# A decoder layer whose last stage is split into a context part on padded tiles and a feed-forward part on full tiles

## What was changed

The last stage becomes two loops. The first does z, gating, y and the second norm on the 19 padded tiles and scatters the rows of x2 to DRAM in a compact order (cpos, computed in the sort and carried with the row as its column 513). The second loads 16 full tiles of x2 and does u, e, d, the third norm and the store. The x1 buffers are a ring of three, the x2 buffers a ring of two; the gate is sigmoid(z) and z squared, both by ScalarE, and one product on VectorE.

```diff
+            for c in range(2):
+                sp.dma_start(sorted_rows.rearrange("(t p) r -> p t r", p=P)[:, :, D + c:D + c + 1], ...
...
+            def load_x1(t):
+                i, k = number(t, 3), place_in(t, 3)
+                if later(i - 2):
+                    hold(sp, sp_passed, x1_free, i - 2)
...
+                sp.dma_start(x1_ring[k], src).then_inc(x1_loaded[k], 16)
+            def load_x2(t):
+                j, k = number(t, 2), place_in(t, 2)
+                if later(j - 1):
+                    hold(sp, sp_passed, e_read, j - 1)
+                hold(sp, sp_passed, x2_scattered, 16 * (j + E))
...
+                sp.dma_start(x2_ring[k], src).then_inc(x2_loaded[k], 16)
...
+            def x1_transposes(t):
+                i, k = number(t, 3), place_in(t, 3)
+                pe.wait_ge(x1_loaded[k], 16 * turn(t, 3) + 16)
...
+            def z_part(t):
+                i = number(t, 3)
+                e = expert_of(t)
+                pe.wait_ge(xt_read, i + 1)
...
# TensorE
+            def x_slot(r, m):
+                z_part((r, m))
+                x1_transposes((r, m + 1))
+                y_part((r, m - 1))
+                gu_transposes((r, m))
# TensorE
+            def f_slot(r, m):
+                e_part((r, m), 0)
+                hid_transposes((r, m))
+                e_part((r, m), 1)
+                x2_transposes((r, m + 1))
+                d_part((r, m))
+                u_part((r, m + 1))
...
                 act.activation(silu, ringA[0][:], ACT.Sigmoid).then_inc(sig_done, 1)
+                act.activation(sq, ringA[0][:], ACT.Square).then_inc(z_read, 1)
...
# ScalarE
+            def x_slot(r, m):
+                z_out((r, m))
+                x_tile_hi(number((r, m), 3) + 1, x1T_hi)
+                g_tile_hi(number((r, m), 3), guT_hi)
...
# GpSimd
+            def x2_out_rows(t):
...
+                pool.indirect_dma_start(x2_rows, bass.IndirectOffsetOnAxis(ap=place_ring[:, k:k + 1], axis=0), x2_out[k], None,
+                                        bounds_check=NTOK - 1, oob_is_err=False).then_inc(x2_scattered, 16)
...
+                link(dve.memset(first_c, 0.0))
+                for e in range(1, E):
+                    link(dve.tensor_tensor(first_c[:, e:e + 1], first_c[:, e - 1:e], total[:, e - 1:e], ALU.add))
+                link(dve.tensor_tensor(base, first_c, earlier, ALU.add))
+                for e in range(E):
+                    link(dve.scalar_tensor_tensor(need[:, e, :], run[:, e, :], base[:, e:e + 1], onehot[:, e, :], ALU.add, ALU.mult))
+                link(dve.tensor_reduce(place_f, need.rearrange("p e t -> p t e"), AX.X, ALU.add))
+                link(dve.tensor_scalar(cpos[:], place_f, -1.0, None, ALU.add))
...
+            def gated(t):
+                i = number(t, 3)
+                dve.wait_ge(z_read, i + 1)
+                dve.tensor_tensor(gu, silu, sq, ALU.mult).then_inc(gu_done, 1)
+            def second_sum(t):
+                i, k = number(t, 3), place_in(t, 3)
+                dve.wait_ge(y_done, i + 1)
...
+                dve.tensor_tensor(ybuf[:], num[:], x1_ring[k][:, 0:D], ALU.add).then_inc(y_read, 1)
...
+                dve.tensor_copy(x2_out[k][:, D:D + 1], x1_ring[k][:, D:D + 1])
+                dve.tensor_copy(place_ring[:, k:k + 1], x1_ring[k][:, D + 1:D + 2]).then_inc(x1_free, 1)
...
# VectorE
+            def x_slot(r, m, scale):
+                i = number((r, m), 3)
+                gated((r, m))
+                x_tile_lo(i + 1, x1T_hi, x1T_lo)
+                if scale:
+                    second_scale((r, m - 2))
+                g_tile_lo(i, guT_hi, guT_lo)
+                if not isinstance(i, int) or i > 0:
+                    second_sum((r, m - 1))
```

More of the change, by code:

```diff
@@ L99, in decoder_layer @@
     sorted_v = sorted_rows.rearrange("(t p) r -> t p r", p=P)
+    x2_rows = nc.dram_tensor("x2_rows", [NTOK, D + 1], F32).ap()
+    x2_v = x2_rows.rearrange("(t p) r -> t p r", p=P)
+    sorted_3 = sorted_rows[0:SORTED // 3 * 3 * P, :].rearrange("(t q p) r -> t q p r", p=P, q=3)
+    x2_2 = x2_rows.rearrange("(t q p) r -> t q p r", p=P, q=2)
     with ExitStack() as stack:
@@ L176, in decoder_layer @@
         sort = sb("sort", [P, 24, NTILE])
-        gu, x2, silu, hid = rope[:, 0, 0, 0, :], rope[:, 0, 0, 1, :], rope[:, 0, 1, 0, :], rope[:, 0, 1, 1, :]
+        gu, sq, silu, hid = rope[:, 0, 0, 0, :], rope[:, 0, 0, 1, :], rope[:, 0, 1, 0, :], rope[:, 0, 1, 1, :]
+        x1_ring = [rows[:, k, 0:D + 2] for k in range(3)]
+        obuf = rows[:, 3, 0:D]
+        vv_flat = vv[:].rearrange("p a t d -> p (a t d)")
+        x2_out = [vv_flat[:, k * (D + 1):(k + 1) * (D + 1)] for k in range(3)]
         probsB_flat = probsB[:].rearrange("p h s -> p (h s)")
-        x1_in = probsB_flat[:, 0:ROW]
-        x1_res = probsB_flat[:, ROW:2 * ROW]
+        x2_ring = [probsB_flat[:, k * (D + 1):(k + 1) * (D + 1)] for k in range(2)]
         acc = rden[:]
-        obuf = vv[:, 0, 0:2, :].rearrange("p t d -> p (t d)")
         lg = sb("lg", [P, GATES])
@@ L188, in decoder_layer @@
         gate = sb("gate", [P, 1])
-        id_next = sb("id_next", [P, 1], I32)
-        id_keep = sb("id_keep", [P, 1], I32)
-        id_now = sb("id_now", [P, 1], I32)
+        id_ring = sb("id_ring", [P, 2], I32)
+        place_ring = sb("place_ring", [P, 3], I32)
+        cpos = sb("cpos", [P, NTILE])
+        stat3 = sb("stat3", [P, 6])
+        var3 = sb("var3", [P, 1])
+        rstd3 = sb("rstd3", [P, 1])
         mv3 = sb("mv3", [P, 2])
@@ L237, in decoder_layer @@
         we_hi_set, we_lo_set = sem("we_hi_set"), sem("we_lo_set")
[L238 to L241, removed]
+        x1_loaded, x1_free = [sem(f"x1_loaded{k}") for k in range(3)], sem("x1_free")
+        xt_done, xt_hi, xt_read = sem("xt_done"), sem("xt_hi"), sem("xt_read")
+        gt_done, gt_hi, gt_read = sem("gt_done"), sem("gt_hi"), sem("gt_read")
+        z_done, sig_done, z_read, gu_done = sem("z_done"), sem("sig_done"), sem("z_read"), sem("gu_done")
+        y_done, y_read = sem("y_done"), sem("y_read")
+        ln2_step, ln2_var, ln2_rstd = sem("ln2_step"), sem("ln2_var"), sem("ln2_rstd")
+        x2_ready, x2_scattered = sem("x2_ready"), sem("x2_scattered")
+        x2_loaded = [sem(f"x2_loaded{k}") for k in range(2)]
         u_done, relu_done = sem("u_done"), sem("relu_done")
@@ L363, in max_units, with number, place_in, turn @@
             return [m for m in range(JM) if MAX_UNIT[m] == u]
+        def number(t, ring):
+            return ring * t[0] + t[1]
+        def place_in(t, ring):
+            return t[1] % ring
+        def turn(t, ring):
+            return t[0] + t[1] // ring
+        def later(value):
+            return not isinstance(value, int) or value > 0
         block = stack.enter_context(nc.Block())
@@ L443, in _ @@
             sp.wait_ge(scattered, 16 * NTILE)
[L444 to L452, removed]
+            def load_x1(t):
+                i, k = number(t, 3), place_in(t, 3)
+                if later(i - 2):
+                    hold(sp, sp_passed, x1_free, i - 2)
+                src = sorted_v[i, :, 0:D + 2] if isinstance(i, int) else sorted_3[bass.ds(t[0], 1), t[1], :, 0:D + 2].rearrange("o p r -> (o p) r")
+                sp.dma_start(x1_ring[k], src).then_inc(x1_loaded[k], 16)
[4 more added lines that the diff above has]
+                hold(sp, sp_passed, x2_scattered, 16 * (j + E))
+                src = x2_v[j, :, :] if isinstance(j, int) else x2_2[bass.ds(t[0], 1), t[1], :, :].rearrange("o p r -> (o p) r")
+                sp.dma_start(x2_ring[k], src).then_inc(x2_loaded[k], 16)
+            for i in range(3):
+                load_x1((0, i))
+            with sp.Fori(1, SORTED // 3) as r:
+                for m in range(3):
+                    load_x1((r, m))
+            load_x1((0, SORTED - 1))
+            for j in range(2):
+                load_x2((0, j))
+            with sp.Fori(1, NTILE // 2) as r:
+                for m in range(2):
+                    load_x2((r, m))
+            sp.wait_ge(out_stored, 16 * NTILE)
         @block.tensor
@@ L671, in _, with expert_of @@
             z_bank, u_bank, y_bank, d_bank = ringA[0], ringA[1], num, den
[L673 to L682, removed]
+            def expert_of(t):
+                return pe.value_load(tile_expert[0:1, bass.ds(number(t, 3), 1)], min_val=0, max_val=E - 1)
             def times(o, l_hi, l_lo, rhs):
@@ L690, in selected @@
                 return lambda k: (ctx_hi[:, e, k, :], ctx_lo[:, e, k, :])
[L692 to L695, removed]
-                times(z_bank[:], x1T_hi, x1T_lo, selected(e)).then_inc(z_done, 1)
-            def y_part(i, e, n):
-                pe.wait_ge(t_read, n + 1)
-                if not isinstance(i, int):
+            def x1_transposes(t):
+                i, k = number(t, 3), place_in(t, 3)
+                pe.wait_ge(x1_loaded[k], 16 * turn(t, 3) + 16)
+                if later(i):
+                    pe.wait_ge(xt_read, i)
```

(299 more changed lines are left out.)

97 lines of the change are left out of this document (14 added, 83 removed).

## What the kernel has to compute

```python
x = _layernorm(x + attention(x))                       # 4 x 512 tokens, D = 512
# context: Wg = Wu = Wd = ctx, expert = min(id // 6250, 3)
g = silu(x @ ctx[e].T); u = x @ ctx[e].T; y = (g * u) @ ctx[e].T   # the ctx[e] of the token
x = _layernorm(x + y)
# feed-forward, router over 8 gates, all sharing one W_expert
top2, _ = top_k(x @ W_gate.T, 2)
rw = softmax(top2)
out = relu(x @ W_up.T) @ W_down.T + sum(rw) * (x @ W_expert)
x = _layernorm(x + out)
```

## The kernel as it stood

| what | value |
|---|---|
| median of 3 runs | 808.37 us (805.52 to 808.49) |
| the profiled execution | 810.1 us, span 808.1 us |
| PE busy | 726.1 us (90%) |
| PEld (weight loads, beside PE) | 557.4 us (69%) |
| DVE busy | 507.7 us (63%) |
| ACT busy | 301.2 us (37%) |
| POOL busy | 221.8 us (27%) |

### One profiled run, no edit

The page is one execution under the profiler, slowest core; times in us unless marked ns, Lnnn a source line. Parts: engine busy times, 40 slices in busy tenths (PEclk is TensorE's granted clock), DMA queues, the critical chain, the costliest instruction groups (busy, mean ns, idle before and its releaser), DMA issues.

```text
span 808.1 us, 14421 instructions
## 1 busy us (share of the span) xinstructions
PE 726.1 (90%) x4404; PEld 557.4 (69%) x4405; DVE 507.7 (63%) x1349; ACT 301.2 (37%) x599; POOL 221.8 (27%) x280
## 2 busy tenths in 40 slices
PE   4769989999999999999988746999999999999994
PEld 3646656677666776656654534888888888888883
DVE  3777886666866677566776542466566666656663
ACT  3514455525545246443466411222222222222220
POOL 0504333326333362343422240011111111111111
PEclk9959999999999999999999986999999999999999
DMA  8568453304543044420457110101010110110100
GB/s 244 154 183 222 118 132 79 80 0 132 152 108 78 0 131 128 133 57 21 131 134 254 56 66 13 27 24 38 15 37 26 39 39 26 39 39 26 38 27 3
DMA packets 41332, 65.69 MB, mean 81 GB/s; under 512 B 11207, under 2 KB 13255, under 8 KB 41296
## 3 DMA queue, kind: packets, MB, share of 16 engines
q1 hardware_dynamic: 36768, 56.85, 26.4%
q0 software_dynamic: 2800, 8.43, 2.8%
q10 hardware_dynamic: 1728, 0.01, 0.1%
HBM read 26.43 MB, written 14.46 MB: 51 GB/s over the span
## 4 chain that ended last, share of the span: by engine, by line
PE 74%; DVE 9%; issue 6%; POOL 4%; ACT 3%; DMA 3%; SPq 0%; POOLq 0%; DVEq 0%; ACTq 0%
PE A L459 12%; PE A L460 11%; PE A L461 11%; PE B L678 4%; PE num L564 4%; PE B L529 4%; PE C L551 4%; PE den L564 3%; PE num L459 2%; PE num L461 2%; PE num L460 2%; POOL rope L932 2%; PE C L461 2%; PE C L459 2%; PE C L460 2%
## 5 line engine op out<-in xcount | busy, mean ns | idle before, releaser
L459 PE MATMUL A<-arena 128*128 128x512 f32 (+2 forms) x472 | 179.6, 380 | 7.8 <-DVE arena L1301 2.9
L460 PE MATMUL A<-arena 128*128 128x512 f32 (+2 forms) x472 | 173.8, 368 | 0.0
L461 PE MATMUL A<-arena 128*128 128x512 f32 (+2 forms) x472 | 173.6, 368 | 0.0
L1077 DVE CUSTOM_DVE_ANT_0 B<-B,cst 128x128 f32<-128x128 f32 (+3 forms) x256 | 122.8, 509 | 79.4 <-PE B L529 74.8
L459 PEld LDWEIGHTS A<-arena 128*128 128x128 f32 x472 | 91.7, 194 | 28.3 <-issue 7.5
L1301 DVE TENSOR_TENSOR arena<-B,arena 128x512 fp32r<-128x512 f32 x77 | 53.0, 688 | 80.0 <-ACT arena L882 80.0
L796 ACT ACTIVATE probsA<-C 128x512 f32<-128x512 f32 (+1 forms) x128 | 62.6, 494 | 105.0 <-PE C L551 104.4
L461 PEld LDWEIGHTS A<-arena 128*128 128x128 f32 x472 | 90.9, 193 | 14.8
L460 PEld LDWEIGHTS A<-arena 128*128 128x128 f32 x472 | 91.6, 194 | 12.3
L551 PE MATMUL C<-arena 128*128 128x256 f32 (+2 forms) x256 | 91.0, 364 | 5.9 <-ACT probsB L796 3.0
L529 PE MATMUL B<-arena 96*128 96x256 f32 (+2 forms) x256 | 82.0, 365 | 14.9 <-DVE mx L1077 9.7
(11 more groups left out here) (154 smaller groups left out, 1321.7 us busy)
## 6 DMA issues: line engine op xcount, KB each, us to landing
arena<-rope SPq DMA_DIRECT2D x192, 128.0 KB, 2.5
probsB<-sorted_rows SPq DMA_DIRECT2D x20, 256.5 KB, 2.6
sorted_rows<-ybuf SPq DMA_DIRECT2D x20, 256.0 KB, 4.0
x_in<-in_x_dram SPq DMA_DIRECT2D x4, 1024.0 KB, 6.6
rows<-in_x_dram SPq DMA_DIRECT2D x4, 1024.0 KB, 7.4
x_in<-in_ctx_dram SPq DMA_DIRECT2D x2, 1024.0 KB, 8.0
rope<-in_ctx_dram SPq DMA_DIRECT2D x2, 1024.0 KB, 8.3
probsA<-in_L_attn_w_qkv_dram SPq DMA_DIRECT2D x2, 768.0 KB, 8.1
```

Source lines behind the costliest of these rows:

```text
L459: pe.matmul(o, l_hi, r_hi, start=first, stop=False)
L460: pe.matmul(o, l_hi, r_lo, start=False, stop=False)
L461: return pe.matmul(o, l_lo, r_hi, start=False, stop=last)
L1077: a = dve.tensor_tensor_reduce(scores, scores, mask[:, S - w:S], 1.0, -3.0e38, ALU.add, ALU.max, mx[:, qt, h:h + 1])
```

## Measured

New time over old: 1.0368, so slower.

| | before | after |
|---|---|---|
| median | 808.43 us | 837.12 us (835.86 to 840.88) |
| ratio to before | | 1.0368 (1.0325 to 1.0411) |
| span of the profiled run | 808.1 us | 835.3 us |
| PE busy | 726.1 us (90%) | 719.0 us (86%) |
| granted clock, mean | 0.962 | 0.943 |

The change made the kernel 3.7% slower, though TensorE has 172 matmuls fewer (4232 for 4404). The page's slices of after show where: in slices 25 to 32 TensorE is busy for seven tenths and its clock is at eight or nine tenths, where before, from slice 26 on, both stood at nine all the way; the last eight slices look as before.

The account below looks back on a forecast made before the run. TensorE was taken to set the last stage's pace. The terms -28 + 37 - 8 + 2.5 gave about +4 us, with perhaps 3 more for expert reads and clock: 815 us, slower, range 798 to 836.

Parts of the forecast that it names:

- Three padded tiles fewer take away 28 us: Feed-forward part of the last stage: three padded tiles fewer at 9.24 us each save 28 us, all on the path.
- A wait of 2.3 us per slot: Context loop: TensorE stands still 2.3 us in about 16 slots, as the x1 buffer's release and load take 5.05 us.
- A period of 8.5 us, which gives back 37 us: Context loop: 6.2 us of TensorE work per tile plus the wait make a period of 8.5 us, costing 37 us.
- 0.36 + 5.05 = 5.41: Context loop: four transposes take 0.36 us; cast, low part, sum, copies, issue and landing of the load take 5.05 us.
- The doubled reads of the expert and a clock that may dip add perhaps 3 us: Doubled register reads of the expert, and a clock that may dip with TensorE 73% busy, add perhaps 3 us.
- The start is 8 us cheaper: Start of the last stage, where tile 0 went alone before: it overlaps better and saves about 8 us.
- the 2.5 us set aside for the longer sort: Sort: eleven small linked operations added there cost some 2.5 us.
- The other side: Context loop: buffers come free in time, 6.2 us per tile, kernel near 775 us; chance of faster 0.20.

## Looking back

### Why the prediction was wrong in size

The forecast was 815 us, slower, with 836 as the upper bound; the kernel took 837.12 us. The direction and its cause were right; the period foretold for the context loop, and so the time that it gives back, was too small.

- **The main cause.** The context loop's ring of three x1 buffers is released too late: VectorE frees the buffer at the end of a slot, and TensorE wants the next load one 2.7 us product later, while hand-over and load take over 5 us. So TensorE stands idle for 2.2 us in each of sixteen slots (turns of the loop), and in thirteen of them works at half clock for some 3 us afterwards. With a fourth buffer, asked for one slot earlier, the kernel took 778.87 us; with the same four buffers and the old release rule it took 840.62 us. Those 62 us hang on that one number, and without it the change is a gain of 3.7% over the kernel before.
- **"Three padded tiles fewer take away 28 us": right.** The feed-forward part of a tile measured 9.2 us, against 9.24 foretold, with TensorE busy all the time.
- **"A wait of 2.3 us per slot": right.** The trace has 35.3 us in 16 waits for the load, 2.2 us each.
- **"A period of 8.5 us, which gives back 37 us": the step that failed.** The period measured 10.36 us, and against the 6.41 us of the loop without the wait sixteen slots lose 16 x 3.95 = 63 us. The missing 1.9 us per slot have three parts.
  - About 1.0 us is the clock. After the idle stretch the granted clock stood at 0.50 (1.2 GHz) for over 3 us in the slot taken apart, and y took 3.96 us; in the next slot, with as long a wait but a clock of 1.00, it took 2.87. After thirteen of the sixteen waits the clock fell and the slots took 10.4 to 11.0 us, after three it did not and they took 9.2 to 9.4. With ten matmuls of no use added in the idle time, the clock stayed at 1.00 and the period fell to 9.34 us, the kernel to 825.75 us. The Trainium skill, "TensorE: Matmul & The Clock Gate", section "HAM oscillation — how this bites in real kernels", describes a loop that waits for a DMA in each turn, lets the clock fall and begins every turn cold. The trace agrees with it in thirteen turns of sixteen, and in three it does not.
  - About 0.5 us, 0.6 at full clock, lies between the x1 transposes and y: 0.86 us and 0.96 us where 0.36 was foretold. The profile ascribes 0.31 us of it to issue. It is not a fixed price of y reading its expert's number, as the kernel with four buffers has the same reads and needs 0.36 us there: the gap shows behind a wait for the load, or right at its landing, and not in a loop without one. What TensorE does in it is not shown.
  - About 0.3 us is small sizes: the chain from the transposes of gu to those of the next x1 measured 5.62 us and not 0.36 + 5.05 = 5.41, and y takes 2.87 us at full clock and not 2.74.
- **"The doubled reads of the expert and a clock that may dip add perhaps 3 us": named, and far too small.** The clock was taken as a chance event of a less busy engine, and it is worth about 1.0 x 16 = 16 us; the gap ahead of y is worth 8 to 10 us more. Most of the 22 us between forecast and result is here.
- **"The start is 8 us cheaper": about right, as far as is known.** Take from the last stage the tiles' own times: 19 x 15.63 us before (the period of ScalarE's sigmoids from 525.08 to 728.29 us, where 15.4 was reckoned), and 19 x (15.63 - 9.23), 16 x 9.23 and the 63 us of the waits after. Outside of them the stage before had 28 us (483.50 to 808.1) and the stage after 18 (484.66 to 835.3). So start and end together are some 10 us cheaper; no run takes the start by itself. The first x1 transposes came 1.2 us later than before (484.66 against 483.50), less than the 2.5 us set aside for the longer sort, but with the same sort other profiled runs began the stage anywhere from 482.20 to 486.57 us, so the sort's price stays open.
- **The other side.** "The loop runs at 6.2 us per tile and the kernel ends near 775 us" was told as what would happen were the buffers free in time. That is what the fourth buffer showed: 6.41 us and 778.87 us.

By the Trainium skill, "SBUF — State Buffer", section "The DMA setup-cost knee", a load has a fixed part of about 2 us whatever its size; with 257 KB at the rate given beside it that is an estimate of 2.6 us, and the trace has 2.6 us in the median. In the page of after, transfers of half the size (128 KB, between two on-chip buffers) land after 2.5 us in the median, so a shorter row would hardly have shortened the wait.

### What to carry to other kernels

Count the depth of a ring from its release to its next use, not by the number of buffers: here three buffers gave only one product's time to a transfer that needed two. When a loop is made shorter, every hand-over that was hidden by the longer one must be measured anew: 15.6 us per tile hid a load and a release that 6.4 us does not. And a short wait of TensorE in each turn costs more than itself, here 3.95 us per turn for a wait of 2.2: price it with the clock that follows and the gap behind it.

### What was not expected of the hardware

- An idle stretch of 2.2 us per turn, with TensorE busy for 78% of the loop, was enough to have the granted clock at 0.50 for over 3 us of work afterwards in the slot taken apart (0.87 over the loop). But three slots of sixteen, every fourth, kept 1.00 after waits as long, so the length of the wait alone does not decide it. With waits of about 1.1 us the mean was 0.98, and with the wait filled by unused matmuls 1.00.
- Ten matmuls of no use made a kernel faster, 825.75 against 837.12 us.
- The load of the same 257 KB landed in 2.6 us where it began as the scatter of x2 rows ended, 2.9 us in the kernel with four buffers (issued 2.2 us behind the issue of the scatter), and 3.3 us where it was issued 1.7 us behind it. That the scatter is the reason was not tested by itself.
- Profiled runs of kernels that differ only in the last stage began it at different times, with the first square of z between 490.61 and 496.90 us. Nothing here explains that; it blurs single spans by some microseconds, so the periods within the stage and the medians are what was compared.
